# Expert outputs added by scatter onto residual sums in DRAM, with one DRAM copy as the tail

**Profiler page.** How to read it: one execution, slowest core, us unless ns; L and a number is a source line. 1 busy time by engine, 2 the same in 40 slices (tenths; PEclk the granted TensorE clock), 3 DMA queues, 4 the chain that set the end, 5 groups by cost and what they waited for, 6 DMA issues and landing times. The chain is left out here.

```text
span 616.8 us, 16885 instructions
## 1 busy us (share of the span) xinstructions
PE 449.9 (73%) x5114; PEld 371.6 (60%) x5115; DVE 423.8 (69%) x1106; ACT 356.7 (58%) x647; POOL 335.2 (54%) x322
## 2 busy tenths in 40 slices
PE   5688416565545878886599999999998999998000
PEld 2277315464323545563489899978877988997000
DVE  3679985577867576745378778877766777876092
ACT  3473556645166675633278777867766777785000
POOL 4522303777774677770046766666764766666100
PEclk9898757657679899997699999999999999999555
DMA  8940310222121454429333323222221222110299
GB/s 221 255 105 2 88 34 19 89 83 87 49 86 48 143 163 133 134 70 188 81 83 80 82 70 83 78 73 77 68 78 52 73 80 65 55 42 14 90 426 300
DMA packets 74907, 62.39 MB, mean 101 GB/s; under 512 B 7635, under 2 KB 68017, under 8 KB 73808
## 3 DMA queue, kind: packets, MB, share of 16 engines
q1 hardware_dynamic: 65936, 44.51, 26.5%
q0 software_dynamic: 8896, 16.94, 8.5%
HBM read 34.37 MB, written 24.28 MB: 95 GB/s over the span
## 5 line engine op out<-in xcount | busy, mean ns | idle before, releaser
L1464 POOL DMA_INDIRECT expert_out<-dens,ct x150 | 175.0, 1167 | 120.2 <-issue 75.5
L469 POOL DMA_INDIRECT sorted_rows<-rows,slot x128 | 129.5, 1012 | 69.5 <-issue 47.5
L1445 DVE SCALAR_TENSOR_TENSOR ex<-p_ga,vup,xn 128x256 f32<-128x256 f32 x150 | 72.0, 480 | 35.5 <-ACT xn L1405 23.7
L1351 PE MATMUL p_cy<-region,rows 128*128 x450 | 87.2, 221 | 0.0
L1350 PE MATMUL p_cy<-region,rows 128*128 x450 | 85.7, 220 | 2.0 <-DVE dens L1424 2.0
L1352 PE MATMUL p_cy<-region,rows 128*128 x450 | 86.6, 219 | 0.0
L1434 DVE SCALAR_TENSOR_TENSOR rows<-ex,rows 128x768 f16<-128x768 f32 x75 | 71.8, 957 | 13.0 <-ACT rows L1391 11.0
L1381 ACT ACTIVATE hid<-p_xT 128x512 f16<-128x512 f16 x75 | 44.8, 597 | 45.9 <-PE p_xT L1317 45.9
L1405 ACT ACTIVATE xn<-p_nd,vcol 128x256 f32<-128x256 f32 x150 | 69.8, 465 | 2.5 <-PE p_nd L1335 2.5
L1391 ACT ACTIVATE rows<-ex 128x768 f16<-128x768 f32 x75 | 63.2, 843 | 4.4 <-DVE ex L1445 1.8
L1123 PE MATMUL p_xT<-identh,rows 128*128 128x128 f16 x128 | 14.5, 283 | 53.7 <-DVE rows L819 48.9
(11 more groups left out here) (242 smaller groups left out, 1254.4 us busy)
## 6 DMA issues: line engine op xcount, KB each, us to landing
ct<-sorted_rows SPq DMA_DIRECT2D x75, 130.0 KB, 2.3
region<-expert_out SPq DMA_DIRECT2D x8, 1024.0 KB, 11.9
wst<-in_L_ffn_We_dram SPq DMA_DIRECT2D x12, 384.0 KB, 4.3
ct<-in_ctx_dram SPq DMA_DIRECT2D x8, 512.0 KB, 5.8
acc<-in_x_dram SPq DMA_DIRECT2D x8, 512.0 KB, 7.4
rows<-rows SPq DMA_DIRECT2D x8, 512.0 KB, 3.8
out_dram<-acc SPq DMA_DIRECT2D x8, 512.0 KB, 6.1
expert_out<-dens,ct POOLq DMA_INDIRECT x150
```

Source lines behind the costliest of these rows:

```text
L469: pool.indirect_dma_start(out=sorted_d, out_offset=bass.IndirectOffsetOnAxis(ap=slot[:, k, j, m:m + 1], axis=0), in_=rows[:, k, j, m, :], ...
L1351: nc.tensor.matmul(to, hh, wl, start=False, stop=False)
L1445: nc.vector.scalar_tensor_tensor(thid[:, c % R, k, :], p_ta[k][:, 0:S], vup[:, bass.ds(e * (2 * KR) + k, 1)], tgl[:, k, :], ALU.add, ALU.m ...
L1464: pool.indirect_dma_start(out=y_d, out_offset=bass.IndirectOffsetOnAxis(ap=tin[:, c, h, P + 1:P + 2].bitcast(U32), axis=0), in_=tyo[:, c % ...
```

**Old kernel.**

| what | before |
|---|---|
| time, median of 3 runs (lowest, highest) | 618.19 us (615.72, 619.23) |
| profiled execution: its own time, its span | 618.51 us, 616.8 us |
| mean granted TensorE clock | 0.863 of full speed |
| TensorE, VectorE, ScalarE, GpSimd busy | 73%, 69%, 58%, 54% |
| load of a tile (130 KB, x75), issue to landing | 2.3 us |
| load of 1 MB of expert_out (x8), issue to landing | 11.9 us |
| store of 512 KB of out (x8), issue to landing | 6.1 us |

**Task.**

```python
x = x + xattn(layernorm(x), ctx, ctx, w, u)
z = layernorm(x).reshape(-1, 128)
ys = geglu(z @ Ws1 + bs1) @ Ws2 + bs2                  # shared part
top_val, top_idx = top_k((z @ Wr + br) / 1.5, 2)       # two experts of 12
weight = onehot(top_idx) . softmax(top_val)
for e in range(12):
    yE[e] = geglu(z @ We1[e] + be1[e]) @ We2[e] + be2[e]
out = x + ys + sum_e weight[:, e] * yE[e]
```

**Change tried.** The sums x + ys are stored from acc to DRAM (y_d, now N rows and three blocks of 256 rows for padding) during the first stage, group by group as they are done. Both outputs of a token now have the token's own row as their destination, and the indirect DMA adds (compute_op=ALU.add). Rows of padding go to the extra rows, and a tile of padding is scattered as well. Two adding scatters that may meet in a row must not be in flight together. Tiles of one expert have no row in common, so a tile waits for the two tiles before it only up to the last tile of another expert: a new table (tileW) holds for every tile the two semaphore values to wait for. The buffers tyo are three instead of five, with one semaphore for each. The third stage is gone: after the last scatter SyncE copies y_d to out with one DRAM-to-DRAM DMA of 256 pieces of 16 KB.

```diff
@@ -38,18 +38,21 @@
     NT = 2 * N // S + E - 1
     CAP = N + S
     ROW = P + 2
-    W, R = 15, 5
+    W, R, Y = 15, 5, 3
     PADROW = E * CAP
-    NOWHERE = 1 << 20
+    PADS = 12
+    COPIES = 256
+    assert PADS >= E - 1 and PADS % Y == 0
+    assert W % Y == 0 and W % R == 0
     assert C == P and KR == 3 and KS == 2 and NG % 2 == 0 and E == 12 and H % T_LEN == 0
 
     xg_d = x.rearrange("b t c -> (b t) c").rearrange("(g j p) c -> g p j c", j=J, p=P)
     cg_d = ctx_in.rearrange("b t c -> (b t) c").rearrange("(g j p) c -> g p j c", j=J, p=P)
-    og_d = out.rearrange("b t c -> (b t) c").rearrange("(g j p) c -> g p j c", j=J, p=P)
-    sorted_d = nc.dram_tensor("sorted_rows", (E * CAP + S, ROW), F32, kind="Internal").ap()
+    sorted_d = nc.dram_tensor("sorted_rows", (E * CAP + PADS * S, ROW), F32, kind="Internal").ap()
     parts_d = nc.dram_tensor("bias_parts", (3, (E + 1) * C), BF16, kind="Internal").ap()
-    y_d = nc.dram_tensor("expert_out", (2 * N, P), F32, kind="Internal").ap()
-    yg_d = y_d.rearrange("(g p j k) c -> g p (j k c)", j=J, p=P, k=2)
+    y_d = nc.dram_tensor("sums", (N + Y * S, P), F32, kind="Internal").ap()
+    yg_d = y_d[0:N, :].rearrange("(g j p) c -> g p j c", j=J, p=P)
+    out_d = out.rearrange("b t c -> (b t) c")
 
     with ExitStack() as ctx:
         def sb(name, shape, dt):
...
@@ -153,14 +156,16 @@
         tin = ctw[:, 0:W * 2 * ROW].rearrange("p (s h r) -> p s h r", s=W, h=2)
         txT = hidw[:, 0:R * S].bitcast(F16).rearrange("p (s l n) -> p s l n", s=R, l=2)
         tgl = xn[:, :, :].rearrange("p j c -> p (j c)")[:, 0:KR * S].rearrange("p (k n) -> p k n", k=KR)
-        tyo = dens[:, :, :].rearrange("p s n -> p (s n)")[:, 0:R * S].rearrange("p (s h c) -> p s h c", s=R, h=2)
+        tyo = dens[:, :, :].rearrange("p s n -> p (s n)")[:, 0:Y * S].rearrange("p (s h c) -> p s h c", s=Y, h=2)
         xTs = [xT[:, 0], xT[:, 1]] + [ctw[:, n * 2 * H:(n + 1) * 2 * H].bitcast(F16).rearrange(
...
             "p (h l n) -> p h l n", h=2, l=2) for n in range(2)]
         roww = rows[:, :, :, :, :].rearrange("p a j m r -> p (a j m r)")
         thl = roww[:, 0:R * KR * S].bitcast(F16).rearrange("p (s l k n) -> p s l k n", s=R, l=2, k=KR)
         exw = ex[:, :, :, :].rearrange("p b t c -> p (b t c)")
         thid = exw[:, 0:R * KR * S].rearrange("p (s k n) -> p s k n", s=R, k=KR)
-        ybuf = region[:, 0:NG * J * 2 * C].rearrange("p (g n) -> p g n", g=NG)
+        turn = gaps[0:1, :, :].rearrange("p q t -> p (q t)")[:, 0:Y * (NT // Y + 1)]
+        tileW = xT[0:1, 0, 0, 0, 0:4 * NT].bitcast(I32).rearrange("p (r d k) -> p r d k", r=NT // W, d=2)
+        pmeta = gaps[:, :, :].rearrange("p q t -> p (q t)")[:, 2 * T_LEN - 4 * PADS:].rearrange("p (q r) -> p q r", r=2)
 
         p_nd = ps("p_nd", [P, 2, H], F32)
         p_ga = ps("p_ga", [P, 2, H], F32)
@@ -177,7 +182,7 @@
         p_pf = p_rt[:, 128:128 + J * E]
         p_cnt = p_rt[:, 256:256 + E]
         p_vec = p_rt[:, 384:384 + NB]
-        p_tile = p_rt[0:1, 0:2 * P]
+        p_tile = p_rt[0:1, 0:4 * P]
         p_tg = [p_ct, p_num, p_den]
         p_ta = [p_g, p_a, p_rt]
         p_tx = p_xT
...
@@ -251,7 +256,8 @@
         tab_done = sem("tab_done")
         padded = sem("padded")
         t_in = [sem(f"t_in{k}") for k in range(W)]
-        t_out = [sem(f"t_out{k}") for k in range(W)]
+        t_out = [sem(f"t_out{k}") for k in range(Y)]
+        first_out = sem("first_out")
         txp_done = sem("txp_done")
         tx_done = sem("tx_done")
         tg_done = sem("tg_done")
@@ -262,13 +268,12 @@
         tlo_done = sem("tlo_done")
         typ_done = sem("typ_done")
         ty_done = sem("ty_done")
-        y_in = [sem(f"y_in{g}") for g in range(NG)]
-        add1 = sem("add1")
-        sum_done = sem("sum_done")
         out_done = sem("out_done")
 
 
-        SW_LOADS, MIX_CONSTS, POOL_CONSTS, DVE_CONSTS, META, TABS = 16 * 8, 4, 18, 8, 4, 4
+        SW_LOADS, MIX_CONSTS, POOL_CONSTS, DVE_CONSTS, META, TABS = 16 * 8, 4, 21, 8, 4, 4
+
+        FIRST = 16
         LNS = 11
 
 
@@ -335,8 +340,10 @@
                 sp.wait_ge(dve_const, DVE_CONSTS)
                 sp.dma_start(parts_d.rearrange("m (e c) -> e m c", c=C), b2t[:, :, :]).then_inc(parts_out, 16)
                 sp.wait_ge(pool_const, POOL_CONSTS)
-                sp.dma_start(sorted_d[PADROW:PADROW + S, :].rearrange("(h p) r -> p h r", p=P),
-                             pad[:, :, :]).then_inc(pad_out, 16)
+                sp.dma_start(sorted_d[PADROW:PADROW + PADS * S, 0:P].rearrange("(q p) r -> p q r", p=P),
+                             pad[:, 0:1, 0:P].to_broadcast([P, 2 * PADS, P])).then_inc(pad_out, 16)
+                sp.dma_start(sorted_d[PADROW:PADROW + PADS * S, P:ROW].rearrange("(q p) r -> p q r", p=P),
+                             pmeta).then_inc(pad_out, 16)
                 sp.wait_ge(parts_out, 16)
                 sp.dma_start(b2s[0:3, :], parts_d).then_inc(parts_in, 16)
                 def weights(e):
...
@@ -352,6 +359,11 @@
                     k = g % 2
                     sp.wait_ge(lo_done, g + 1)
                     sp.dma_start(rows[:, k, :, 1, 0:C], rows[:, k, :, 0, 0:C]).then_inc(rows_done[k], 16)
+
+                def whole(g):
+
+                    sp.wait_ge(acc_done, 2 * g + 2)
+                    sp.dma_start(yg_d[g, :, :, :], acc[:, g * J:(g + 1) * J, :]).then_inc(first_out, 16)
 
                 weights(0)
                 weights(1)
@@ -360,8 +372,13 @@
                         for e in experts(g):
                             weights(e)
                     second(g)
+                    if g > HALF:
+                        for n in ffns(g - 1):
+                            whole(n)
                 for e in experts(NG):
                     weights(e)
+                for g in ffns(NG - 1):
+                    whole(g)
 
                 sp.wait_ge(tab_done, 1)
                 ends = nc.values_load_multi_w_load_instructions(
@@ -370,7 +387,9 @@
                 for e in range(E):
                     sp.dma_start(sorted_d[bass.ds(ends[e], S), :].rearrange("(h p) r -> p h r", p=P),
                                  pad[:, :, :]).then_inc(padded, 16)
-                sp.wait_ge(pad_out, 16)
+                for g in ffns(NG):
+                    whole(g)
+                sp.wait_ge(pad_out, 32)
                 sp.wait_ge(padded, 16 * E)
                 for k in range(2):
 
@@ -435,7 +454,7 @@
                                      allow_small_or_imprecise_dtypes=True))
                 const(nc.gpsimd.iota(ebase[:, :], pattern=[[CAP, E]], base=0, channel_multiplier=0,
                                      allow_small_or_imprecise_dtypes=True))
-                const(nc.gpsimd.iota(dest[:, :, :], pattern=[[2, J], [1, 2]], base=0, channel_multiplier=2 * J,
+                const(nc.gpsimd.iota(dest[:, :, :], pattern=[[P, J], [0, 2]], base=0, channel_multiplier=1,
                                      allow_small_or_imprecise_dtypes=True))
                 const(nc.gpsimd.iota(tileno[:, :], pattern=[[1, 1]], base=0, channel_multiplier=1,
                                      allow_small_or_imprecise_dtypes=True))
@@ -447,7 +466,17 @@
                                             ALU.subtract).then_inc(x2_done, 1)
 
                 const(nc.gpsimd.memset(pad[:, :, :], 0.0))
-                behind(lambda: nc.gpsimd.memset(pad[:, :, P + 1:P + 2].bitcast(I32), NOWHERE))
+                behind(lambda: nc.gpsimd.iota(pad[:, :, P + 1].bitcast(I32), pattern=[[P, 2]], base=N, channel_multiplier=1))
+                for k in range(Y):
+                    pool.wait_ge(pool_const, n[0])
+                    pool.dma_start(y_d[N + k * S:N + (k + 1) * S, :].rearrange("(h p) c -> p h c", p=P),
+                                   pad[:, :, 0:C]).then_inc(t_out[k], 16)
+                pool.wait_ge(mixp_done, NM)
+                const(nc.gpsimd.iota(turn.rearrange("p (q r) -> p q r", r=Y), pattern=[[32, NT // Y + 1], [0, Y]],
+                                     base=FIRST - 32, channel_multiplier=0, allow_small_or_imprecise_dtypes=True))
+                const(nc.gpsimd.memset(pmeta[:, :, 0], 0.0))
+                const(nc.gpsimd.iota(pmeta[:, :, 1].bitcast(I32), pattern=[[0, PADS // Y], [P, 2 * Y]], base=N,
+                                     channel_multiplier=1))
                 n_left = POOL_CONSTS - n[0]
                 for k in range(n_left):
                     const(nc.gpsimd.memset(tab[:, k, :], 0.0))
...
@@ -882,7 +911,7 @@
                     dve.wait_ge(tab_step, TABS * g + 1)
                     nc.vector.tensor_tensor(hist[:, :], hist[:, :], seen[:, :], ALU.add).then_inc(tab_step, 1)
                     dve.wait_ge(meta_done, META * g + 1)
-                    nc.vector.tensor_scalar(dest[:, :, :], dest[:, :, :], 2.0 * G, None, ALU.add).then_inc(tab_step, 1)
+                    nc.vector.tensor_scalar(dest[:, :, :], dest[:, :, :], float(G), None, ALU.add).then_inc(tab_step, 1)
```

(90 more changed lines are left out.)

**Predicted.** The prediction took TensorE to bound the expert stage and DMA the tail. A tail gain of 21.4 us, less 4 us in the expert stage and 2 us between stages, gave 15 us net: 603 us, range 592 to 624.

**After the run.** New time over old: 1.0585, so slower.

The changed kernel takes 654.19 us (median of 4 runs, 651.09 to 655.74) against 617.92 us of the kernel before (median of 4 runs): a ratio of 1.0585, 95% interval 1.0535 to 1.0634. It is slower by 36 us, where 15 us of gain were forecast. The profiled execution took 654.47 us, its span is 652.8 us.

The account below looks back on a forecast made before the run.

Parts of the forecast that it names:

- 42.9 us of old tail: After GpSimd's last scatter: the time to the end of the span, DMA-bound, claimed to be removed.
- 21.5 us: New tail: last addition landing 2.5 us, DRAM copy 18 us, issue and end 1 us; a gain of 21.4 us.
- 2 us between the stages: Between the stages: five more small vector operations and two table rows, at 0.2 us each, cost 2 us.
- the stage term of 4 us: Expert stage: trailing padding tiles, now written too, and the last lag cost about 4 us; TensorE hardly delayed.
- the price of a scatter: Expert stage, GpSimd: a tile's two scatters were taken at 0.98 us each, with 0.30 us between.
- wins back 0.7 us per tile: Expert stage: GpSimd repeats every 2.6 us against a 3.3 us period, regaining about 4 us over an expert's six tiles.
- The argument on slack: Expert stage: GpSimd wins back waits at expert changes, three buffers cover the lag, and TensorE is hardly delayed.
- the prediction's 2.5 us: At each change of expert: GpSimd's wait for the tile before to land costs about 2.5 us.
- the bounds of 12 and 24 us: Tail copy of 4.2 MB: 12 us at 350 GB/s, 24 us if reading and writing share that rate.
- The way to the other side: Expert stage: adding scatter 0.5 us dearer or landing after 6 us, GpSimd sets the period, about 635 us; slower overall 0.14.

**Why the prediction was wrong.**

The prediction was 603 us, from 42.9 us of old tail replaced by 21.5 us, less 4 us for the expert stage (what the waits and the padding tiles were to cost) and 2 us between the stages. Measured were 654.19 us against 617.92: the stage term of 4 us came out as 61.0 us.

**The main cause.** An indirect DMA of 128 rows that adds occupies GpSimd for 1.55 us; the same one that only writes took 0.98 us (medians of 150). A tile needs two of them and two gaps of 0.30 us: 3.7 us in place of 2.6 us. In the kernel before a tile took 3.45 us (258.65 us for 75 tiles, of which TensorE was busy about 248), so GpSimd went from an engine with slack to the one that sets the pace. With the adding alone taken out of the changed kernel it took 590.48 us, 4% less than the kernel before. With the waits at changes of expert taken out and the adding kept it took 627.39 us, and with both taken out 589.74 us. So the adding costs 37.7 us by itself, and nearly all the rest of the loss is waits that it leaves no room to win back.

**The step that failed** is the price of a scatter: the prediction put the 0.98 us of a plain scatter for an adding one, and from it "wins back 0.7 us per tile". With 1.55 us nothing is won back, and the waits count almost in full. At changes of expert, where they were predicted to vanish in the slack, they cost 0.7 us when the scatters are plain (590.48 against 589.74 us, less than the runs scatter) and 25 to 27 us when they add (654.19 against 627.39 us; 25 by the ratios to the kernel before, which was measured beside each). The trace says the same: twelve gaps of 2.55 to 3.38 us on GpSimd, 33.9 us in all, and gaps of 0.30 us between all the other scatters.

The argument on slack was right for a plain scatter, and even cautious: with the adding alone taken out the stretch from the first scatter to the last took 257.7 us against 258.65 us before, 1 us less, where 4 us more were put down.

The size of one wait came out near the prediction's 2.5 us, partly by luck: it was taken from the landing of a load, and is made up of other parts. At one change the data lands 1.65 us after GpSimd's record ends, and GpSimd starts again 0.94 us after that, 2.6 us in all. The Trainium skill's "DMA: Bandwidth & Descriptors", section "Anatomy of one DMA", gives about 2.0 us for the part of a DMA that does not grow with its size, setup and completion together. Here it was more: the adding scatter took 3.2 us from the start of its record to the landing, 1.55 us of them GpSimd's record. The same page of the Trainium skill, section "Rules for kernel authors", says why the waits can't simply go: an accumulating DMA reads its destination and writes it later, and another write that lands in between is lost. No run here let two additions meet in a row.

**The tail** was better than predicted: 17.3 us instead of 21.5 us, so the gain is 25.6 us and not 21.4 us. The copy of 4.2 MB lands 15.2 us after its issue, where 18 us and 1 us had been put down, and it is issued 1.7 us after the last scatter's end, where 2.5 us had been. The copy lies between the bounds of 12 and 24 us that were given for it.

**Between the stages** 2 us were predicted for the table's additional operations; the first scatter starts 0.6 us later. The table's vector operations took about 6.8 us instead of 5.1, but they run while the shared part of the last tokens is under way, which ends about 12 us later.

**The way to the other side** that the prediction named, an adding scatter 0.5 us longer than a plain one, with GpSimd setting the period and the waits not won back, is the one that came, at 0.57 us; but it was given 635 us, and all ways to a slower kernel together a chance of 0.14. Done with the measured 1.55 us it would have been 75 tiles of 3.7 us, 278 us, and eleven waits of 2.3 us over a plain gap, 25 us: 303 us in place of 258.65, and with a tail 21.4 us shorter about 641 us. The measured stretch was 319.65 us. The 17 us over the 303 are the twelfth gap and the longer ones among them (5 us), and records of some scatters that last up to 2.34 us and not 1.55 (243.9 us in all, where 150 of 1.55 us are 233); 4 us of them come back in the shorter tail.

**What was not the cause.** VectorE's 72.7 us of waiting for one of three buffers looks like the price of having two fewer. With five buffers the kernel took 655.75 us. Nor are the DMA engines full: in 100 us of the stage their share is 47%, and the queue of the scatters has about a third. Nor is it TensorE's clock: the granted clock was 1.00 in 100 us of the stage before and 0.95 in the changed kernel, but with the waits taken out and the adding kept it was 1.00, and that kernel still was slower than before (627.39 against 616.18 us).

The sum of the stretches closes: +0.6 us before the scatters, +61.0 us in them, -25.6 us behind them, +36.0 us in all. Of the 61 us, 34 us are there with the adding and no waits (292.5 against 258.65 us) and 27 us come with the waits.

What stays open: why an adding scatter takes GpSimd longer. The trace shows that it has more packets (below), but no run changes the packets without the adding. Why single scatters have records of 1.7 to 2.3 us stays open as well.

**What to carry to other kernels.**

Before a DMA takes over an addition, price the issue on GpSimd for the adding form, not for the plain one, and compare two sums for one period: the issuing engine's, and that of the engine that sets the pace now. Here the same waits were worth less than 1 us where GpSimd had slack and 25 to 27 us where it had none; recompute the slack after each part of a change before calling any wait hidden. A long wait for buffers on the engine ahead is no reason for more buffers while the engine behind stands still only for waits of its own.

**What the runs showed of the hardware that was not expected.**

- An adding scatter of 128 rows of 512 bytes takes GpSimd 1.55 us, a plain one 0.98 us: the medians in three traces of either kind.
- Packets: over 100 us of the stage the software queue had 1768 packets for 55 plain scatters, 32 for each, and 6624 in the changed kernel. That is 46 times 144, and the whole page says the same: the changed kernel has 25840 packets and the same kernel with plain scatters 9040, so each of the 150 scatters has 112 more, 144 for an adding one. Both pages have 18.76 MB. 144 is the sum of 128 rows and 16 DMA engines, and 32 is two for each engine; that this is where they come from is a guess from the numbers. The queue's share of the DMA engines in those 100 us rose from 10.4% to 33.7%:

```profile
q0 software_dynamic: 6624, 3.02, 33.7%
q1 hardware_dynamic: 6528, 3.20, 12.9%
```

  (the queues of the changed kernel from 440 to 540 us: packets, MB, share). With plain scatters in the changed kernel the same 100 us have

```profile
q0 software_dynamic: 1760, 3.61, 10.9%
```

- One copy from DRAM to DRAM of 4.19 MB in 256 pieces landed 15.2 us after its issue, 276 GB/s with every byte counted once, though it is both read and written. The old tail, 8.4 MB loaded and 4.2 MB stored, moved 12.6 MB at 350 GB/s.
